# LN1 tiles 12 to 31 turned by transposing DMAs through DRAM instead of by TensorE and VectorE

**Profiler page.** How to read it: one execution, slowest core, us unless ns; L and a number is a source line. 1 busy time by engine, 2 the same in 40 slices (tenths; PEclk the granted TensorE clock), 3 DMA queues, 4 the chain that set the end, 5 groups by cost and what they waited for, 6 DMA issues and landing times.

```text
span 1666.2 us, 22573 instructions; the slowest of 8 cores (1660.4 to 1666.2 us)
## 1 busy us (share of the span) xinstructions
PE 1625.6 (98%) x8552; PEld 802.7 (48%) x8552; DVE 663.4 (40%) x1262; ACT 384.8 (23%) x690; POOL 94.8 (6%) x91
## 2 busy tenths in 40 slices
PE   4999999999999999998999999999999999999998
PEld 2445446656555555553444444444444444444443
DVE  4544101202112223244403474555644745556447
ACT  1333331121212121223303204114032041140220
POOL 2222000001000001111100000000000000000000
PEclk9999999999999999999999999999999999999999
DMA  9832100404227156489471220221201202202101
GB/s 197 199 101 77 38 1 14 121 1 105 73 50 153 55 124 133 121 188 236 102 169 59 52 101 1 65 88 23 98 33 40 102 12 64 89 1 89 38 14 64
DMA packets 79306, 136.96 MB, mean 82 GB/s; under 512 B 37888, under 2 KB 46152, under 8 KB 77920
## 3 DMA queue, kind: packets, MB, share of 16 engines
q1 hardware_dynamic: 63344, 110.34, 20.9%
q0 software_dynamic: 15856, 25.18, 10.4%
HBM read 109.24 MB, written 42.01 MB: 91 GB/s over the span
## 4 chain that ended last, share of the span: by engine, by line
PE 93%; DMA 5%; DVE 1%; POOL 0%; issue 0%; ACT 0%; SPq 0%; DVEq 0%; POOLq 0%; ACTq 0%
PE psC L364 18%; PE psA L384 12%; PE psB L384 12%; PE ptr L364 9%; PE psC L299 7%; PE psA L324 4%; PE psA L323 4%; PE psB L325 4%; PE psB L299 3%; PE psC L285 3%; PE ptr L299 3%; PE psB L247 3%; PE psA L247 3%; PE psC L270 2%; DMA wv_s<-wvT 2%; PE psB L285 2%
## 5 line engine op out<-in xcount | busy, mean ns | idle before, releaser
L364 PE MATMUL psC<-lt,w 128*128 128x512 bf16 x1368 | 311.2, 380 | 6.5 <-DMA lt<-rl 6.5
L580 DVE SCALAR_TENSOR_TENSOR xo<-b2v,gtok,xo 128x1024 f32<-128x1024 bf16 x224 | 287.4, 1283 | 20.8 <-DVE xo L580 0.5
L384 PE MATMUL psA<-w,hT 128*128 128x512 bf16 x1024 | 223.7, 379 | 2.0 <-DVE xo L587 2.0
L384 PE MATMUL psB<-w,hT 128*128 128x512 bf16 x1024 | 223.6, 379 | 0.0
L364 PEld LDWEIGHTS psC<-lt,w 128*128 128x128 bf16 x1368 | 134.1, 98 | 168.7 <-issue 8.9
L702 ACT ACTIVATE hT<-psC,b1s 128x512 bf16<-128x512 f32 x171 | 117.6, 688 | 397.0 <-PE psC L364 397.0
L571 DVE TENSOR_TENSOR hT<-hT,gbc 128x512 bf16<-128x512 bf16 x256 | 102.8, 424 | 240.3 <-ACT hT L702 231.3
L506 DVE RECIPROCAL small<-psB 128x1 f32<-128x1 f32 x32 | 5.4, 168 | 438.6 <-PE psB L325 438.6
L323 PE MATMUL psA<-vK,pT 128*128 128x344 bf16 x528 | 163.2, 309 | 0.3 <-DVE pT L500 0.3
L324 PE MATMUL psA<-vK,pT 128*128 128x344 bf16 x528 | 163.2, 309 | 0.0
L325 PE MATMUL psB<-vK,pT 128*128 128x337 bf16 x528 | 162.1, 307 | 0.0
(11 more groups left out here) (94 smaller groups left out, 1179.5 us busy)
## 6 DMA issues: line engine op xcount, KB each, us to landing
xb<-x SPq DMA_DIRECT2D x64, 512.0 KB, 4.2
x_scr<-xb SPq DMA_DIRECT2D x32, 512.0 KB, 6.9
xo<-x_scr SPq DMA_DIRECT2D x32, 512.0 KB, 3.3
out<-xo SPq DMA_DIRECT2D x32, 512.0 KB, 2.6
w<-w1s POOLq DMA_DIRECT2D x8, 1024.0 KB, 23.1
ln_scr<-ln SPq DMA_DIRECT2D x32, 256.0 KB, 4.9
w<-w2s POOLq DMA_DIRECT2D x8, 1024.0 KB, 14.7
gbc<-g_scr SPq DMA_DIRECT2D x8, 1024.0 KB, 4.7
```

What stands on the lines that cost most here:

```text
L364: mm = pe.matmul(hb[hk % 3], w1[:, kd, hc * 128:(hc + 1) * 128], lt[gx % 2][:, kd, :], start=(kd == 0), stop=(kd == KD - 1))
L384: mm = pe.matmul(pv[tl % 2][:, half * 512:(half + 1) * 512], lhs, w2[:, hc, half * 512:(half + 1) * 512], start=(p == 0), stop=(gx > 0 and ...
L580: chain(v.scalar_tensor_tensor(xt[:], b2v[:, e, :], gtok[idx // 4 % 2][:, idx % 4, e:e + 1], xt[:], ALU.mult, ALU.add))
```

**Starting point.**

| what | us |
|---|---|
| median of 3 runs | 1672.56 |
| lowest to highest | 1669.86 to 1672.93 |
| span of the profiled execution, slowest core (core 7) | 1666.2 |
| spans of the 8 cores in it | 1660.4 to 1666.2 |
| TensorE matmul busy in that span | 1625.6 (98%) |
| VectorE / ScalarE / GpSimd busy | 663.4 / 384.8 / 94.8 |

**Computes.**

```python
def _layernorm(x, axis=-1, eps=1e-5):
    m = jnp.mean(x, axis=axis, keepdims=True)
    v = jnp.var(x, axis=axis, keepdims=True)
    return (x - m) / jnp.sqrt(v + eps)
...
def _L0_attn_ref(x, Wq, Wk, Wv):           # x: (8, 4096, 1024), layer-normed
    q = jnp.einsum('bnd,kd->bnk', x, Wq)
    k = jnp.einsum('bnd,kd->bnk', x, Wk)
    v = jnp.einsum('bnd,vd->bnv', x, Wv)
    scores = jnp.einsum('bqk,bnk->bqn', q, k) / jnp.sqrt(jnp.float32(dk))
    ...                                    # causal mask, softmax
    context = jnp.einsum('bqn,bnv->bqv', probs, v)
...
x = x + _L0_attn_ref(_layernorm(x, axis=-1), L0_attn_Wq, L0_attn_Wk, L0_attn_Wv)
x = x + _L0_ffn_ref(_layernorm(x, axis=-1), ...)
```

**Change tried.** Tiles 0 to 11 are turned as before. From tile 12 on SyncE stores each normed tile from `ln` to a DRAM tensor `ln1_scr`, waits for that store, and starts a transposing DMA from there into `xT`. `turn_x` and `x_turned` are not run for these tiles; `v_tile` and the first query blocks wait for the DMA, and a buffer `ln` is free again once its store has landed. SyncE's program is one sequence, so the order of the loads, stores and transposes in it is fixed.

```diff
+PE_TURNED = 12
...
+def turned_by_dma(t):
+    return 16 * ((t - PE_TURNED) // 2 + 1)
...
+    ln1_scr = nc.dram_tensor("ln1_scr", [NT, 128, D], BF16, kind="Internal").ap()
...
             def v_tile(t):
-                pe.wait_ge(e_xt, t + 1)
+                if t < PE_TURNED:
+                    pe.wait_ge(e_xt, t + 1)
+                else:
+                    pe.wait_ge(d_xt[t % 2], turned_by_dma(t))
...
             turn_x(0)
             for t in range(NT):
-                if t + 1 < NT:
+                if t + 1 < PE_TURNED:
                     turn_x(t + 1)
                 v_tile(t)
...
-                if t + 1 < NT:
+                if t + 1 < PE_TURNED:
                     x_turned(t + 1)
...
             def ln1_apply(t):
                 gp.wait_ge(e_nm, t + 1)
-                if t >= 2:
+                if 2 <= t < PE_TURNED + 2:
                     gp.wait_ge(e_tr, t - 1)
+                elif t >= PE_TURNED + 2:
+                    gp.wait_ge(d_l1[t % 2], turned_by_dma(t - 2))
...
+            def store_ln1(t):
+                sp.wait_ge(e_xn, t + 1)
+                sp.dma_start(out=ln1_scr[t], in_=ln[t % 2][:]).then_inc(d_l1[t % 2], 16)
+
+            def turn_ln1(t):
+                sp.wait_ge(d_l1[t % 2], turned_by_dma(t))
+                sp.dma_start_transpose(out=xT[:, :, t * 128:(t + 1) * 128],
+                                       in_=ln1_scr[t]).then_inc(d_xt[t % 2], 16)
...
             for t in range(4, NT):
                 load_x(t)
-            for n in range(3):
-                reload_x(n)
+                if t - 4 >= PE_TURNED:
+                    store_ln1(t - 4)
+                if t - 5 >= PE_TURNED:
+                    turn_ln1(t - 5)
+            for t in range(NT - 4, NT):
+                if t < NT - 1:
+                    reload_x(t - NT + 4)
+                store_ln1(t)
+                turn_ln1(t - 1)
+            turn_ln1(NT - 1)
```

More of the change, by code:

```diff
@@ L187, in build @@
         d_x = [S("d_x%d" % i) for i in range(4)]
+        d_l1 = [S("d_l1_%d" % i) for i in range(2)]
+        d_xt = [S("d_xt%d" % i) for i in range(2)]
         d_wv = [S("d_wv%d" % i) for i in range(2)]
@@ L280, in query_block @@
                     pe.wait_ge(e_vc, NT)
-                    pe.wait_ge(e_xt, NT)
+                    pe.wait_ge(e_xt, PE_TURNED)
+                    pe.wait_ge(d_xt[0], turned_by_dma(NT - 2))
+                    pe.wait_ge(d_xt[1], turned_by_dma(NT - 1))
                 else:
@@ L755, in ln2_apply @@
                 if n < 2:
-                    gp.wait_ge(e_tr, NT)
+                    gp.wait_ge(d_l1[n % 2], turned_by_dma(NT - 2 + n))
                 else:
```

**Outcome.** Run time went up by 1.3%.

The changed kernel takes 1693.66 us (median of 4 runs, 1692.61 to 1695.32) where the kernel before takes 1671.21 (1669.06 to 1672.93, 4 runs, one more than above): slower by 22.5 us, ratio 1.0132 with a 95% interval of 1.0119 to 1.0145. The profiled execution's slowest core, core 6, has a span of 1691.0 us (before: 1666.2, core 7).

The account below looks back on a forecast made before the run. TensorE was taken to bound the stage; 1.1 us gained by tile 19 plus 4.95 us behind it, about 6, less one for a pace without margin, gave 5 us faster: 1667.5 us, range 1663 to 1674.

Parts of the forecast that it names:

- TensorE bounds the stage, and a turn costs it 0.45 us: V tiles: TensorE runs without pause from tile 11; removing 20 turns at 0.45 us each takes off 9.0 us.
- A first wait of 3 us where the DMA path takes over: At V tile 12: store of 4.9 us and transposing DMA of 3.8 make TensorE wait about 3 us.
- The pace of 3.45 us a tile, set by two `ln` buffers: After tile 12: store landing 4.9 plus 2 us for every two tiles, 3.45 us a tile, just matching TensorE.
- The weight products behind tile 19 let the path run far ahead: Behind tile 19: 27 us of weight products give the DMA path its lead; the last eleven turns save 4.95 us.
- The way to the other side: Until tile 19: shared queues, store 6.5 us, transpose 5, pace 4.25; net 2 us lost, 1675 us; chance of slower 0.17.

**Why the prediction was wrong.**

**The main cause.** The change made the kernel 22.5 us slower because it put two DMAs of more than 5 us each between the norming of a tile and its use, while ScalarE's program still let the norming run only four tiles ahead of TensorE: the reciprocal deviation of tile t + 4 is made after the drain of V tile t. With ScalarE allowed three tiles more, and every DMA the same, the kernel took 1670.2 us in place of 1693.7 (the kernel before took 1670.5 beside the first and 1671.2 beside the second).

**TensorE bounds the stage, and a turn costs it 0.45 us: right.** The distance of V tiles fell from 3.90 to 3.45 us wherever nothing was waited for, and with 12 tiles moved and no waits V tile 31 came 5.4 us earlier, which is 12 times 0.45.

**A first wait of 3 us where the DMA path takes over: right in kind, too small.** It was 7.2 us on the slowest core, 4.7 to 7.9 on the eight. The store took 4.96 us, as put in; the transposing DMA 7.43 us and not 3.8. The 3.8 was a median from later stages, where four transposes were issued back to back; in this stage they landed in 3.3 to 8.1 us, median 5.3. How much of the 7.43 is due to the load and store that were under way was not isolated. The Trainium skill, page "Advanced Engine Details and Errata", section "X-Bar Transpose (TRN2)", says that transposing DMAs are as fast as regular ones; the trace agrees in this stage by the medians, 5.4 us to landing for a store of 256 KB and 5.3 for a transposing DMA of the same tile.

**The pace of 3.45 us a tile, set by two `ln` buffers: the step that failed.** The prediction put the pace at store landing plus 2 us for every two tiles, a loop over the store and the two buffers, and looked no further for what the norming itself waits for. A longer loop passes through TensorE and ScalarE. From V tile 23 to V tile 26 it took 13.75 us: 3.6 for the V tile, 1.8 from its end to a finished shift (the last step of VectorE before the norming) by way of ScalarE's drain, 1.2 of norming, about 0.9 of SyncE's issues, 5.67 of transposing DMA, and 0.6 of gaps between them. That is 4.58 us a tile, where TensorE needs 3.45. Together with the first wait it put V tile 19 at 123.01 us, 16.0 later than before, where the prediction had it 1.1 earlier. With a DMA of 3.8 us, as in the kernel before, the same loop would take about 11.9 us for three tiles, or 4.0 each (an estimate from these rows), still slower than TensorE. The loop spans three tiles because SyncE issues the transpose of a tile behind the store of the next. A second loop, through the tile's own store, spans four tiles in about 18.3 us with the medians of 5.4 and 5.3 us, 4.6 each (an estimate from these rows), so another order in SyncE's program alone would hardly have raised the pace; that was not run.

**The weight products behind tile 19 let the path run far ahead: wrong, for the same reason.** During those 27.6 us GpSimd normed nothing; it waited 33.28 us, since ScalarE drained the products one after the other as TensorE made them, and the next reciprocal deviation stood behind them in its program. Tile 22, stored before the products, still came late, as its transposing DMA stood in SyncE's program behind the store of tile 23, which wasn't normed yet. So the eleven turns behind the products, put down as a sure gain of 4.95 us, came with 12.8 us of waits. With ScalarE allowed the three tiles more, the same eleven distances fell to 37.99 us from 52.06.

**The way to the other side: slower, but not by the cause that was named.** It priced slower DMAs through the same two-buffer loop, 1675 us. Slower DMAs were there (in this stage stores landed in a median of 5.4 us, transposes in 5.3), but traffic was not the main cause: with the turns put back on TensorE and the same DMAs made beside them, at a DMA share of 1.01, the kernel took 1668.2 us, no more than the kernel before (1670.5 beside it). What is true of it is that the path alone couldn't keep 3.45 us a tile in the stretch before the weight products: with ScalarE ahead tiles 12 to 19 still took 4.24 us each, held by stores that landed in 5.6 to 6.8 us, and the transposing DMAs beside TensorE's turns came 4.34 us apart. So an order that lets ScalarE run ahead gives the 22.5 us back (1670.2 us against 1670.5 before), and a gain needs the first wait hidden too: with the DMA path from tile 20 on and ScalarE ahead the kernel took 1664.5 us, 6.0 below the kernel before.

**A cost not in the sum: the clock.** Waits of TensorE cost more than their length: four V tiles behind waits ran at a lower granted clock and took 4.9 to 5.3 us in place of 3.6, 6.0 us together on core 6.

**What to carry to other kernels.**

Before a step that TensorE does is moved to a path with a longer latency, follow that path back through every in-order program, ScalarE's and SyncE's too, until it returns to TensorE: the time around that loop, divided by the tiles that it spans, is the pace. A stretch in which TensorE does other work gives the path a lead only if nothing on the path stands behind that work in some engine's program. The profile of the kernel before didn't show this loop as a wait of TensorE, since there it had slack; it has to be summed from rows and from the order of the code.

**What the runs showed of the hardware.**

The clock fell in waits of a few us. Windows of core 6, kernel after, around the first wait (busy time by engine, granted clock, DMA share, GB/s):

```profile
84.00:86.50 2.50, 0.00 (x0) 0.00 (x0) 0.00 (x0) 0.00 (x0) 1.19 (x1) 0.50 1.22 183
86.50:91.50 5.00, 4.92 (x16) 1.95 (x17) 0.00 (x0) 0.00 (x0) 0.00 (x0) 0.68 1.05 314
91.50:95.00 3.50, 3.50 (x18) 1.57 (x17) 1.58 (x4) 1.32 (x3) 0.90 (x1) 1.00 0.27 60
```

The granted clock is 0.50, the lower of TensorE's two levels (1.2 GHz), at the end of the 7.07 us in which TensorE stood idle ahead of V tile 12, still so for part of that tile, and 1.00 (2.4 GHz) behind it. The Trainium skill, page "TensorE: Matmul & The Clock Gate", section "What's actually happening", gives these two levels and no other; the means of 0.50 and 1.00 agree with it, and 0.68 is a stretch with both. The length of one wait alone didn't tell which tile would be slow: behind 1.97 us V tile 19 took 5.30, behind 2.47 us V tile 22 took 3.61.

A DMA's time to landing in one stage was a poor measure for another: loads of x landed in a median of 3.3 us in this stage of the kernel before, in 5.1 with stores and transposes among them.

A transposing DMA also costs its issuing engine more: in the changed kernel each of the 20 held SyncE for 1.23 to 2.19 us (median 1.45), and a store of the same tile for 0.34 to 0.56 (median 0.39). SyncE issues in order, so what stands behind waits for that: behind the one issued at 78.91 us the next load went out at 80.37.
